# S4 layer and LoRA feed-forward on eight cores: both normalisations move to GpSimd, the first transpose to TensorE

**Profiler page.** How to read it: one execution, slowest core, us unless ns; L and a number is a source line. 1 busy time by engine, 2 the same in 40 slices (tenths; PEclk the granted TensorE clock), 3 DMA queues, 4 the chain that set the end, 5 groups by cost and what they waited for, 6 DMA issues and landing times.

```text
span 731.8 us, 9536 instructions; the slowest of 8 cores (717.6 to 731.8 us)
## 1 busy us (share of the span) xinstructions
PE 618.0 (84%) x3335; PEld 316.0 (43%) x3335; DVE 252.9 (35%) x614; ACT 252.1 (34%) x461; POOL 42.8 (6%) x82
## 2 busy tenths in 40 slices
PE   0872724559888989599999999999999999999992
PEld 0860423335554544244444444444444444444441
DVE  4473356667767642000030030030030044433343
ACT  1030575578878765020030030030021043333333
POOL 1200100000000000201101100021000000000000
PEclk9975667679998999989999999999999999999997
DMA  6999799988999599898895795579997079999994
GB/s 188 254 155 104 126 215 262 280 239 227 290 264 291 100 227 244 159 178 141 135 219 92 129 209 103 85 162 168 172 200 263 1 219 278 302 294 309 316 333 174
DMA packets 98212, 148.34 MB, mean 203 GB/s; under 512 B 74643, under 2 KB 75604, under 8 KB 93524
## 3 DMA queue, kind: packets, MB, share of 16 engines
q1 hardware_dynamic: 83062, 105.27, 50.6%
q0 software_dynamic: 15104, 42.47, 37.4%
HBM read 129.23 MB, written 44.06 MB: 237 GB/s over the span
## 4 chain that ended last, share of the span: by engine, by line
PE 67%; DMA 8%; ACT 7%; DVE 6%; SPq 4%; issue 4%; another core or an unknown queue 2%; DVEq 0%; ACTq 0%; POOL 0%; POOLq 0%
PE pffn L626 26%; PE pffn L653 23%; PE pffn L633 4%; PE pconv L529 4%; DMA xb<-u 3%; SPq L323 2%; ACT n1b L994 2%; DMA lbr<-lora_bt 2%; DVE bnst L772 2%; ACT n2b L1050 1%; PE psq L473 1%; PE pst L519 1%; DMA n2fm<-n2b 1%; PE pconv L534 1%
## 5 line engine op out<-in xcount | busy, mean ns | idle before, releaser
L626 PE MATMUL pffn<-lbuf,n2fm 128*128 128x512 bf16 x896 | 194.2, 379 | 0.1
L626 PEld LDWEIGHTS pffn<-lbuf,n2fm 128*128 128x128 bf16 x896 | 87.5, 98 | 106.2 <-issue 1.0
L653 PE MATMUL pffn<-w,n2fm 128*128 128x512 bf16 x512 | 113.1, 379 | 0.0
L933 DVE TENSOR_SCALAR_CACHE_REDUCE fst<-pffn 128x512 f32<-128x512 f32 x32 | 22.1, 691 | 221.2 <-PE pffn L637 221.2
L1071 ACT ACTIVATE fjunk<-fst 128x512 bf16<-128x512 f32 x32 | 20.2, 631 | 206.4 <-DVE fst L933 206.4
L653 PEld LDWEIGHTS pffn<-w,n2fm 128*128 128x128 bf16 x512 | 50.0, 98 | 60.5
L867 DVE SCALAR_TENSOR_TENSOR ya<-xb,ds,pconv 128x512 f32<-128x512 f32 x64 | 47.8, 747 | 43.9 <-PE pconv L534 37.9
L555 PE MATMUL pff<-lbuf,n2fm 128*128 128x512 bf16 x256 | 56.6, 379 | 1.7 <-DVE fst L905 1.1
L653 PE MATMUL pffn<-lbuf,n2fm 128*128 128x512 bf16 x256 | 56.6, 379 | 0.0
L529 PE MATMUL pconv<-tb,n2fm 128*128 128x512 bf16 (+3 forms) x256 | 54.5, 343 | 0.0
L1087 ACT ACTIVATE fr<-fr,nbf,rsf 128x1024 f32<-128x1024 f32 x32 | 37.1, 1231 | 43.6 <-DMA fr<-f_scr 41.7
(11 more groups left out here) (189 smaller groups left out, 566.2 us busy)
## 6 DMA issues: line engine op xcount, KB each, us to landing
lbuf<-wk POOLq DMA_DIRECT2D x48, 512.0 KB, 9.2
xb<-u SPq DMA_DIRECT2D x8, 2048.0 KB, 9.6
x_scr<-xb SPq DMA_DIRECT2D x8, 2048.0 KB, 8.3
f_scr<-fst SPq DMA_DIRECT2D x40, 256.0 KB, 7.7
x1a<-x_scr SPq DMA_DIRECT2D x5, 2048.0 KB, 10.0
fr<-f_scr SPq DMA_DIRECT2D x8, 1280.0 KB, 10.9
y<-x1a SPq DMA_DIRECT2D x20, 512.0 KB, 6.5
w<-wk POOLq DMA_DIRECT2D x16, 512.0 KB, 12.8
```

Source lines behind the costliest of these rows:

```text
L626: i = t.matmul(out=pffn[t2][:, :], lhsT=fmcol(f, t2), rhs=lbuf[:, 512 * f:512 * f + 512], start=(f == 0), stop=False)
L653: t.matmul(out=pffn[n % 8][:, :], lhsT=fmcol(f, t2), rhs=wsrc[:, 512 * f:512 * f + 512], start=(f == 0), stop=False)
```

**Timings so far.**

| | before |
|---|---|
| median of 3 runs (lowest, highest) | 738.41 us (734.56, 820.74) |
| the profiled execution: time, span of the slowest core | 733.36 us, 731.8 us |
| spans of the eight cores | 717.6 to 731.8 us |
| first chunk of `conv` in the chain of waits | 80.2 us |
| column 1 of the feed-forward begins | 319.2 us |
| last matmul ends | 718 us |
| 25 us of one tile (209 to 234): PE, DVE, ACT busy | 22.2, 17.9, 19.8 us |

**Reference program.**

```python
x = x + layernorm(s4(layernorm(x)))     # s4: causal convolution of each row (4,096 long) with a kernel K, plus D*u
x = x + layernorm(ffn(layernorm(x)))    # ffn: x @ W (4096x4096) + bias + LoRA (gated and shared)
```

**Change tried.** GpSimd writes both normalised tiles, `n1b` in four pieces and `n2b` in one, in the same queue that issues the weight loads. TensorE transposes `n1b` by matmuls with the identity, one group of four behind each chunk of the previous tile's convolution, through one PSUM bank (`ptr`); `pconv` goes from four banks to three. ScalarE copies each transposed bank to `n2fm`; for tile 0 alone VectorE copies half of them. The second transpose stays a DMA; its place in the queue and that of the load of the next input tile are swapped. The 16 filler matmuls ahead of `conv` are gone. In the prologue, small constants are packed into fewer loads, filler matmuls (`keep_busy`) stand between the squarings, `band` is loaded from ScalarE's queue, and the statistics of tile 1 are taken after the squarings. The first products of LoRA B (now two chunks) move from ahead of the loop to tile 1, the sums of LoRA A to tiles 1 and 2, and the load and the products of the other six chunks into column 1. The loads of `w5` start somewhat later. Lines that begin with # say which engine a piece belongs to.

```diff
-    s.dma_start(out=fmtile(t_i), in_=n1b[:, :], transpose=True)      # sync: transpose1, gone
...
 # GpSimd: both normalisations, in the queue that also issues the weight loads
+            def norm1(t_i):
+                g.wait_ge(v_l1, L1 * t_i + 4)
+                for q in range(4):
+                    if t_i >= 1:
+                        g.wait_ge(t_tr, NCH * (t_i - 1) + 2 * q + 2)
+                    g.tensor_scalar(out=n1b[:, 1024 * q:1024 * q + 1024], in0=xb[t_i % 3][:, 1024 * q:1024 * q + 1024],
+                                    scalar1=rs1[:, t_i:t_i + 1], scalar2=nb1[:, t_i:t_i + 1],
+                                    op0=OP.mult, op1=OP.add).then_inc(g_n1, 1)
+
+            def norm2(t_i):
+                g.wait_ge(v_l2, L2 * t_i + 4)
+                if t_i >= 1:
+                    g.wait_ge(d_tr2, 16 * t_i)
+                g.tensor_scalar(out=n2b[:, :], in0=xb[t_i % 3][:, :], scalar1=rs2[:, t_i:t_i + 1],
+                                scalar2=nb2[:, t_i:t_i + 1], op0=OP.mult, op1=OP.add).then_inc(g_n2, 1)
+            norm1(0)
...
+                if kg < NG and j % 2 == 0:
+                    norm1(j // 2 + 1)
+                    if j >= 2:
+                        norm2(j // 2 - 1)
                 if kg == NG:
...
+                    for t_i in range(NG // 2 + 1, TT + 2):
+                        if t_i < TT:
+                            norm1(t_i)
+                        norm2(t_i - 2)
...
 # TensorE: the transposes of the next tile, one group behind each chunk of conv
+            def transpose_group(t_i, g_i):
+                t.wait_ge(g_n1, 4 * t_i + g_i // 2 + 1)
...
+                    t.wait_ge(*(tr_done(t_i, g_i - 1) if g_i >= 1 else tr_done(t_i - 1, 7 if t_i > 1 else 6)))
+                bank = tr_bank0[g_i % 2] if t_i == 0 else ptr
+                for k in range(NLOC):
+                    i = t.matmul(out=bank[:, P * k:P * k + P], lhsT=n1b[:, 512 * g_i + P * k:512 * g_i + P * k + P],
+                                 rhs=identb, start=True, stop=True)
+                i.then_inc(t_tr, 1)
...
             def conv(t_i):
-                if t_i >= 3:
-                    for _k in range(16):
-                        t.matmul(out=pst[0][:, :], lhsT=rb[:, 0:P], rhs=tb[:, :], start=True, stop=True)
-                t.wait_ge(d_tr1, 16 * (t_i + 1))
                 for cc in range(NCH):
...
+                    t.wait_ge(*tr_done(t_i, cc))
...
+                    if t_i + 1 < TT:
+                        transpose_group(t_i + 1, cc)
...
 # TensorE: seven later chunks of LoRA B, before in front of the second column, now in its last part (six of them)
-                    t.wait_ge(d_lb, 64)
...
-                    for r in range(1, 8):
...
+                    if oc == 1 and t2 >= 2:
+                        if t2 == 2:
+                            t.wait_ge(d_lb, 64)
+                        t.wait_ge(v_f, t2 - 1)
+                        for k in range(4):
+                            i = t.matmul(out=pffn[t2 - 2][0:NS, :], lhsT=ghl[:, NS * k:NS * k + NS],
+                                         rhs=w6[:, LB1 * k + 512 * (t2 - 2):LB1 * k + 512 * (t2 - 1)],
+                                         start=(k == 0), stop=(k == 3))
+                        i.then_inc(t_lb, 1)
...
 # ScalarE: copies the transposed banks inside the chunk loop; writes neither n1b nor n2b
                     for gg in range(NCH + 1):
+                        if i + 1 < TT and gg - 1 in ACT_TR:
+                            s.wait_ge(t_tr, NCH * (i + 1) + gg)
+                            s.activation(out=trout(i + 1, gg - 1), in_=ptr[:, :], func=AF.Identity).then_inc(a_tr, 1)
                         if gg < NCH - 1:
...
-                    s.activation(out=n2b[:, :], in_=xb[i % 3][:, :], func=AF.Identity, bias=nb2[:, i:i + 1],
-                                 scale=rs2[:, i:i + 1]).then_inc(a_n2, 1)
...
 # VectorE: order of the statistics of the input tiles
+                    if 1 <= i < TT - 1:
+                        ln1_finish(i + 1)
                     v.wait_ge(v_l1, L1 * i + 4)
...
-                    if 2 <= i < TT - 1:
-                        ln1_finish(i + 1)
```

More of the change, by code:

```diff
@@ L34 @@
 N_JUNK = 3
+WARM_ROWS = 33
+WARM_M0 = 4
+WARM_BAND = 10
+ACT_TR = (0, 1, 2, 3, 4, 5, 6, 7)
+DVE_TR = ()
+NCV = 3
+CP_LS, CP_LAM, CP_CT, CP_D, CP_GATE, CP_BP = 0, 1, 3, 4, 5, 9
 NQ = 4
@@ L53, in host_constants @@
     _CONSTS = {
[L54 to L57, removed]
+        "eyeb": np.concatenate([eye[::-1], eye], axis=1).astype(ml_dtypes.bfloat16),
+        "rot": np.concatenate([e2, eye, np.tile(np.eye(RANK, dtype=np.float32), (4, 1))], axis=1),
     }
@@ L146, in build_nc @@
         n1b = tl("n1b", [P, D], BF16)
[L147 to L151, removed]
+        xb = [tl(f"xb{i}", [P, D]) for i in range(3)]
         pro = ExitStack()
@@ L252, in build_nc @@
         c = loop_psum.enter_context
-        pconv = [c(nc.psum_tensor(f"pconv{i}", [P, 512], F32)) for i in range(4)]
+        pconv = [c(nc.psum_tensor(f"pconv{i}", [P, 512], F32)) for i in range(NCV)]
+        ptr = c(nc.psum_tensor("ptr", [P, 512], F32))
         pst = [c(nc.psum_tensor(f"pst{i}", [P, 512], F32)) for i in range(2)]
@@ L280, in build_nc, with trout, tr_done @@
         lora_bank = [pff, pax]
-        lb_bank = [pst[0], pst[1], pax, pconv[3]]
+        tr_bank0 = [ptr, pff]
+        def trout(t_i, g_i):
+            return n2fm[:, D * t_i + 512 * g_i:D * t_i + 512 * g_i + 512]
+        def tr_done(t_i, g_i):
+            if t_i == 0:
+                return (a_tr, g_i // 2 + 1) if g_i % 2 == 0 else (v_tr, g_i // 2 + 1)
+            if g_i in ACT_TR:
+                return a_tr, 4 + len(ACT_TR) * (t_i - 1) + ACT_TR.index(g_i) + 1
+            return v_tr, 4 + len(DVE_TR) * (t_i - 1) + DVE_TR.index(g_i) + 1
         x1buf = [0, 0, 1, 0, 1, 0, 1, 0]
@@ L418, in _ @@
                 oc, j = kg // NG, kg % NG
+                if kg == 2 * NG:
+                    for k in range(3):
+                        g.wait_ge(d_x1out[k], 16 * ((TT - 1 - k) // 3 + 1))
+                    for k in range(2):
+                        g.wait_ge(d_f0[k], 16 * 4)
+                    g.wait_ge(a_sqf0, TT)
+                    for k in range(4):
+                        g.dma_start(out=w6[:, LB1 * k:LB1 * k + LB1], in_=lora_bt[P * k:P * k + P, LB0:D]).then_inc(d_lb, 16)
                 if oc == NF and j == 0:
@@ L438, in _ @@
                 g.dma_start(out=lbuf[:, GW * j:GW * j + GW], in_=wblock(oc if oc < NF else 7, j)).then_inc(d_w[j], 16)
-                if 2 <= oc < NF and j % 3 == 2 and n5 < NG:
+                if (oc, j) in ((2, 7), (3, 1), (3, 4), (3, 7)):
                     if n5 == 0:
[L441 to L446, removed]
+                        g.wait_ge(t_lb, 8)
+                    for j5 in range(n5, n5 + 2):
                         g.dma_start(out=w5[:, GW * j5:GW * j5 + GW], in_=wblock(5, j5)).then_inc(d_w5[j5], 16)
@@ L457, in power_t, with keep_busy @@
                 return mp[i % N_MP][:, P:2 * P]
-            t.wait_ge(d_pb, 32)
+            def keep_busy(count):
+                for _k in range(count):
+                    t.matmul(out=pax[:, :], lhsT=tra[:, 3 * CH:3 * CH + P], rhs=tra[:, 3 * CH:4 * CH], start=True, stop=True)
+            t.wait_ge(v_fill, 1)
+            t.wait_ge(d_pb, 16)
             t.wait_ge(v_pro, VP["bps"])
             t.matmul(out=prb[:, 0:1], lhsT=vcts[:, :], rhs=bps[:, 1:2], start=True, stop=True).then_inc(t_bc, 1)
+            keep_busy(WARM_ROWS)
             t.wait_ge(v_pro, VP["rows"])
@@ L545, in lora_a_product, with lora_a_sum @@
                 i.then_inc(t_ax, 1)
+            def lora_a_sum(r):
+                for j in range(8):
+                    ch = 8 * r + j
+                    for k in range(4):
+                        ins = t.matmul(out=lora_bank[r % 2][:, NS * j:NS * j + NS],
+                                       lhsT=lat[:, D * k + P * ch:D * k + P * ch + P],
+                                       rhs=ghl[:, NS * k:NS * k + NS], start=(k == 0), stop=(k == 3))
+                ins.then_inc(t_la, 1)
             def ffn_first(t_i):
@@ L560, in ffn_first @@
                          start=False, stop=True).then_inc(t_f0, 1)
[L562 to L566, removed]
-                               start=(k == 0), stop=(k == 3))
-            ins.then_inc(t_lb, 1)
+            for g_i in range(NCH):
+                transpose_group(0, g_i)
+            keep_busy(WARM_BAND)
+            t.wait_ge(d_cst, 16)
             t.wait_ge(d_band, 16)
-            t.matmul(out=pxo[:, :], lhsT=antib[:, :], rhs=band[:, :], start=True, stop=True).then_inc(t_tb, 1)
+            t.matmul(out=pxo[:, :], lhsT=antib, rhs=band[:, :], start=True, stop=True).then_inc(t_tb, 1)
             t.wait_ge(a_rb, 1)
@@ L578, in _ @@
                     conv(i)
-                if i < 2:
-                    t.wait_ge(d_la, 64)
-                    for r in (2 * i, 2 * i + 1):
-                        if r >= 2:
```

(96 more changed lines are left out.)

208 lines of the change are left out of this document (78 added, 130 removed).

**After the run.** New time over old: 0.9895, so faster.

The changed kernel takes 729.38 us (median of 6 runs, 728.14 to 730.88), the kernel before 735.06 us on the same chip: ratio 0.9895, 95% interval 0.9863 to 0.9926. That is a gain of 1%, beyond the noise, where a loss of 2 us had been forecast.

What follows compares the result with a forecast made beforehand. Ahead of column 1 a chain through all engines sets the time; from there TensorE is full for 400 us. Terms: -10 + 18 - 15 + 5 + 3 + 1 = +2, hence 740 us, no change, range 716 to 768.

Steps and rivals of the forecast that it cites:

- The prologue: Before the first convolution: the 15.8 us wait goes, some 6 us of transposes, copies and statistics replace it; gain 10 us.
- the wait for LoRA B: Between the squarings and the first convolution TensorE waits 15.8 us for this load; the change was to remove it.
- The tiles: Convolution of tile 2 to that of tile 7: 28.5 us a tile against 24.8, a loss of 18 us over five.
- ScalarE's bank copies: In a tile's chunks: each copy, near 0.63 us, joins ScalarE's 1.08 us pace; eight chunks cost about 5 us more.
- Tiles 0 and 1: The first two tiles, ahead of the five counted ones: about even.
- In front of column 1: The 15.91 us LoRA B load goes, 15 us gained; weight block gives back 3 and GpSimd's slower n2 1.
- The first weight block: At column 1: gives back 3 us of the 15 us gained there.
- GpSimd's n2: Ahead of column 1: slower on GpSimd, gives back 1 us of the 15 us gained there.
- GpSimd's price: Normalisation passes moved to GpSimd: no row gave their time, 5 us a pass was taken.
- the feared end near 780 us: GpSimd needs some 10 us a pass, n2b and xb's reload come 10 us later; chance of any slower result 0.33.
- The products of LoRA B in column 1: Six products placed inside column 1 give back 5 us of the 15 us gained ahead of it.

**Why the prediction was wrong.**

The main cause of the outcome is the prologue. With all filler matmuls of the prologue left out, the changed kernel took 735.98 us, a ratio of 0.9994 (0.9962 to 1.0027) to the kernel before: the fillers are as large as the whole measured gain of 1%, and in the time, which is the slowest core's, the rest cancels. Over the mean of the cores the fillers give 7.1 us, and that rest is 17 us gained in front of column 1 and 9.6 more in the prologue, against 24 us lost in the tiles, 6.6 in columns 1 to 4 and 1.5 at the end, a loss of some 5.5 us; the mean span fell only from 726.1 to 724.7 us, while the slowest core of the profiled executions went from 731.8 to 727.9 us.

- **The prologue, forecast 10 us shorter, is the step that failed.** It got 16.7 us shorter in the mean, 19.6 from slowest core to slowest core (80.2 to 60.6 us). The forecast counted only the wait for LoRA B and what takes its place, and those 8 us (23.4 us from the last squaring to the convolution before, 15.4 after) were near. It left out the fillers and the packed loads, though the change names both. The first squaring begins 3.9 us earlier (17.62 instead of 21.53 us), as the first matmul does (4.88 instead of 8.74); that this is the packed loads is read in the trace, no run put them back. The 17 squarings and what belongs to them take 27.6 instead of 35.3 us; with all fillers left out a step from squaring to squaring took 1.87 instead of 1.36 us, and the first convolution began 7.1 us later in the mean. The rows that would have told it were there, in TensorE's timeline before:

```profile
25.27 0.76 PE L473 MATMUL psq<-mp 128*128 128x128 f32 x2
...
27.14 0.76 PE L473 MATMUL psq<-mp 128*128 128x128 f32 x2
...
40.06 0.39 PE L473 MATMUL psq<-mp 128*128 128x128 f32 x2
```

The same two matmuls took 0.76 us at the start of that stretch and 0.39 us at 40 us, once the products beside them had grown from 1 column to 256, so half the time of each was to be had. The granted clock tells only part of it. Before, it reads 1.00 (2.4 GHz) from 21 to 45 us, with the 0.76 us in it, and about 0.5 (1.2 GHz) from 45 to 57 us, behind a wait of TensorE of 2.3 us; after, it reads 1.00 over all squarings. So that the fillers shorten a step is shown, and that the clock is the whole reason isn't. The Trainium skill ("TensorE: Matmul & The Clock Gate", What's actually happening) says that the throttled state is the default and that activity releases it. The runs with and without fillers agree in the length of a step, 1.36 against 1.87 us.
- **The tiles, forecast 18 us longer over five of them, were right in size by luck and wrong in reason.** They got 18.1 us longer, but by -1.7 to +9.2 us each instead of 3.7. The forecast blamed ScalarE's bank copies, 5 us a tile, by adding their 0.63 us to the chunk's 1.08. But durations on ScalarE overlap, as the rows of before already showed (the accumulator read begins at 216.60 us, ahead of the square's end at 216.69). In the trace the chunks follow each other every 1.26 us, after 1.04 before, so the copies can have cost 0.22 us a chunk at most; TensorE's four transposes alone take that. When VectorE took half of the copies the kernel got slower, 737.50 us. What holds a tile besides is the order: the next tile's n1b, its transposes and their copy stand between the first and the second chunk, 4.21 us apart where it had been 2.96. With the transposes two chunks later, and the last ones where TensorE is idle, the tiles 4 and 5 went from 28.2 to 26.0 us, near the 24.9 of before. Tile 3 alone lost 9.2 us; there the first column waits 2.8 us for weight blocks, issued behind both normalisations, two LoRA products stand in front of it, and a third behind it waits 2.4 us for the transpose of n2. That is read in the trace; no run took it apart.
- **Tiles 0 and 1, forecast even:** tile 0 lost 6.1 us. Before, the statistics of tile 2 were taken while TensorE waited for LoRA B; they now stand at the end of tile 0. The wait that went had been partly used. That, too, is read in the trace.
- **In front of column 1, forecast 11 us shorter: 17.** The first weight block was to cost 3 us and GpSimd's n2 1 us. TensorE waited 1.3 us for the block, and n2 took GpSimd 3.75 us against ScalarE's 3.80. The remaining 3 us are in the last tile: its eight evictions take 7.0 us from first to last in the mean instead of 10.1, as no pass of ScalarE stands in front of the state copy of the second chunk. With n2 put back on ScalarE that tile's second eviction came 6.1 us behind the first instead of 0.9.
- **GpSimd's price, assumed 5 us a pass,** was 3.75 us for n2b and 4.72 for n1b in four pieces. So the feared end near 780 us, with a pass of 10 us, did not come. The Trainium skill ("GPSIMD Engine Reference", Elementwise — side-by-side cycle accounting) states 1.03 cycles an element for k ≤ 2, with a clock of 1.2 GHz. The estimate from it for 4,096 elements, 3.5 us, is some 6% below the 3.75 us of this trace.
- **The products of LoRA B in column 1, forecast 5 us, cost 6.6.** The end of the last columns, not in the forecast, cost 1.5 us in the mean, and more on the slowest core, where the last scaling waits 4.26 us for a load after TensorE is through. When half of that load was left out, it took as long on that core, and so did the kernel (729.99 us).
- **Of the part that gives the change its name, n2 on GpSimd carries it, too.** With n2 put back on ScalarE the kernel took 762.01 us. n2 was then ready earlier, the DMA transpose of the first tile began some 9 us sooner but took 18 to 31 us instead of 16 to 19, and ScalarE waited for the n2 buffer. Writing n2 ahead of n1 on GpSimd also began the transpose sooner, and also lost, 744.09 us. Why the transpose takes longer the earlier it begins isn't settled: the reload of the input tile and two weight blocks were issued beside it in either case, and LoRA's loads had landed by 65 us. What n1 on GpSimd and its transpose on TensorE are worth by themselves stays open: no run put them back.

**What to carry to other kernels.**

Read each line of a diff for what it does to the first stage of the path as well: fillers in the prologue, which the title doesn't name, were worth as much here as the whole gain. Take the pace of a loop from start to start of the same instruction, not from the sum of durations on one engine. And work moved to an idle engine is worth what stands behind it in the queues: an output that is ready sooner can make a later transfer longer.

**What the runs showed of the hardware.**

- The DMA transpose of a 128x4096 bf16 tile took 4.8 to 5.0 us with no bulk load under way (tiles 5 to 7), 9 to 12 us with the 2 MB reload of the input tile beside it (tiles 3, 4), 16 to 19 us in tiles 0 to 2, where weight loads are issued too, and 16 to 36 us there in the two kernels that began the first of them some 9 us sooner. In the kernel before, where the reload is issued behind the transpose and not ahead of it, the same transpose took 4.8 to 10.3 us in every tile; no run put the order back. The next transfer of the same queue was issued only when it ended (118.93 us behind a transpose from 87.66 to 118.82 us, while VectorE had written what it sends by 109.2 us).
- On one core, the load of half a row of f took 10 to 14 us where the whole had taken 11 to 13 us; on the other seven it took 7.8 to 10.8 us in the median instead of 11.1 to 12.2.
- A copy of a 128x512 bank from PSUM took ScalarE 0.60 us and VectorE 0.69 us.
- Two f32 matmuls of a squaring took 0.76 us before and 0.46 us with filler matmuls between the squarings, both where the granted clock reads 1.00.
